# Half of the q-and-k squares on GpSimd, a score half ahead of the last norms, and loops of eight rounds instead of four

## The diff under test

The squares of the upper half (h = 1) are computed by GpSimd from the copy in SBUF instead of by ScalarE from PSUM, and ScalarE gives the bank back after the copy. TensorE's norms wait for both. The first half of the scores moves ahead of the last of the four norm groups. All engines' loops hold eight rounds: eight are written out ahead, and the loop runs 7 times.

```diff
+UNROLL = 8
...
         def periods(eng, body):
-            for n in range(4):
+            for n in range(UNROLL):
                 body(n)
-            with eng.Fori(1, LAST // 4) as s:
-                for u in range(4):
+            with eng.Fori(1, LAST // UNROLL) as s:
+                for u in range(UNROLL):
                     body((s, u))
...
 # GpSimd
+                def square(n, j):
+                    part = qk[:, 4 * j:4 * j + 4, 1, :]
+                    pool.wait_ge(ring_emptied, tile_done(n, "qk", 2 * j + 1))
+                    nc.gpsimd.tensor_tensor(sq[:, 4 * j:4 * j + 4, 1, :], part, part, ALU.mult).then_inc(squared, 1)
...
                 def period(n):
+                    if live(n, 0):
+                        for j in range(4):
+                            square(n, j)
                     if live(n, 1):
                         add_x(n, 0)
...
 # ScalarE, q_and_k
-                        nc.scalar.activation(qk[:, 4 * j:4 * j + 4, h, :], bank, ACT.Identity)
-                        nc.scalar.activation(sq[:, 4 * j:4 * j + 4, h, :], bank, ACT.Square
-                                             ).then_inc(ring_emptied, 1)
+                        copied = nc.scalar.activation(qk[:, 4 * j:4 * j + 4, h, :], bank, ACT.Identity)
+                        if h:
+                            copied.then_inc(ring_emptied, 1)
+                        else:
+                            nc.scalar.activation(sq[:, 4 * j:4 * j + 4, h, :], bank, ACT.Square
+                                                 ).then_inc(ring_emptied, 1)
...
 # TensorE, norms
-                    emptied(n, "qk", 2 * j + 1)
+                    emptied(n, "qk", 2 * j)
+                    wait(pe, squared, n, 4, j + 1)
...
 # TensorE, period
                         norms(n, 2)
+                        score(n, 0)
                         norms(n, 3)
-                        score(n, 0)
```

More of the change, by code:

```diff
@@ L338, in mix_phase @@
         u_done = sem("u_done")
+        squared = sem("squared")
         norm_full = sem("norm_full")
@@ L369, in at @@
             s, u = n
-            assert per * 4 + c > 0
-            return s * (4 * per) + (per * u + c)
+            assert per * UNROLL + c > 0
+            return s * (UNROLL * per) + (per * u + c)
         def wait(eng, sem_, n, per, c):
@@ L390, in tiles_before @@
             s, u = n
-            return s * (4 * len(RING)) + (tiles_before(40 + u, pos) - 40 * len(RING))
+            return s * (UNROLL * len(RING)) + (tiles_before(40 + u, pos) - 40 * len(RING))
         def tile_done(n, *tile):
@@ L406, in bank_freed @@
             value = tiles_before(spot // RING_LEN, spot % RING_LEN) + 1
-            return value if isinstance(n, int) else n[0] * (4 * len(RING)) + (value - 40 * len(RING))
+            return value if isinstance(n, int) else n[0] * (UNROLL * len(RING)) + (value - 40 * len(RING))
         def ring_bank(*tile):
@@ L458, in strip_of @@
                     s, u = n
-                    return s + (u + ahead) // B, (u + ahead) % B
+                    return s * (UNROLL // B) + (u + ahead) // B, (u + ahead) % B
                 def load_y(n, ahead):
@@ L487, in period @@
                 def period(n):
-                    u = n % 4 if isinstance(n, int) else n[1]
+                    u = (n if isinstance(n, int) else n[1]) % B
                     if u == 2 and live(n, 2):
@@ L497, in _ @@
                 load_y(0, 0)
-                for n in range(4):
+                for n in range(UNROLL):
                     period(n)
-                with sp.Fori(1, LAST // 4 - 1) as s:
-                    for u in range(4):
+                with sp.Fori(1, LAST // UNROLL - 1) as s:
+                    for u in range(UNROLL):
                         period((s, u))
-                for n in range(LAST - 4, LAST + 3):
+                for n in range(LAST - UNROLL, LAST + 3):
                     period(n)
@@ L555, in period @@
                         else:
-                            pool.wait_ge(coef_loaded, n[0] * 32 + (n[1] - 2) // B * 32 + 32)
+                            pool.wait_ge(coef_loaded, n[0] * (UNROLL // B * 32) + ((n[1] - 2) // B * 32 + 32))
                         for q in range(4):
```

## The program it belongs to

```python
# x: (4, 256, 256, 64); group norm, then a two-dimensional DCT -> x_dct
xb = x_dct.reshape(bs, C, hh, K, ww, K)                    # K = 8: blocks of 8x8
x_tri = jnp.transpose(xb, (0, 2, 4, 3, 5, 1)).reshape(bs, hh * ww, K * K, C)
q = _l2norm(split(x_tri @ Wq))                             # x / sqrt(sum of squares)
k = _l2norm(split(x_tri @ Wk))                             # 4 heads of 16 channels
v = split(x_tri @ Wv)
attn = softmax(jnp.einsum('bnhdm,bnhem->bnhde', q, k) * rescale)
x_low = (attn @ v) @ proj_w + proj_b                       # put back in place
h1 = gelu(conv3x3_depthwise(gelu(conv1x1(x_dct, c1a_w)), c1b_w))
x_conv = h1 + x_dct
x_high = gelu(conv1x1(x_conv, c2_w)) + x_conv
x_out = coef * x_low + (1.0 - coef) * x_high + x_dct
# inverse DCT in both directions, then added to x
```

## Baseline

| what | before |
|---|---|
| median of 3 runs | 4558.13 us (4554.15 to 4564.74) |
| the profiled execution, its own time | 4561.5 us |
| its span | 4559.8 us |
| TensorE, matmuls busy | 3830.7 us, 84% |
| VectorE busy | 2700.7 us, 59% |
| ScalarE busy | 2507.5 us, 55% |
| GpSimd busy | 1330.9 us, 29% |

### One profiled run, no edit

The page is one execution under the profiler, slowest core; times in us unless marked ns, Lnnn a source line. Parts: engine busy times, 40 slices in busy tenths (PEclk is TensorE's granted clock), DMA queues, the critical chain, the costliest instruction groups (busy, mean ns, idle before and its releaser), DMA issues. The chain is left out here.

```text
span 4559.8 us, 160482 instructions
## 1 busy us (share of the span) xinstructions
PE 3830.7 (84%) x69392; PEld 2444.1 (54%) x69392; DVE 2700.7 (59%) x3200; ACT 2507.5 (55%) x3977; POOL 1330.9 (29%) x869
## 2 busy tenths in 40 slices
PE   4779757888888888888888888888888888869998
PEld 2334335666566656665656656666656566533333
DVE  5665425666655666555666655666656666636666
ACT  2445435666566666566666656566666666622322
POOL 0000002434433434333434333333434343420000
PEclk9899878888898889898888888888898988889999
DMA  6576322222222222232222222222222222169999
GB/s 244 225 274 261 127 84 46 44 60 48 54 56 54 54 46 62 44 65 44 53 49 58 45 61 58 45 61 46 57 52 54 49 59 45 42 223 404 404 404 361
DMA packets 738225, 515.15 MB, mean 113 GB/s; under 512 B 610464, under 2 KB 612640, under 8 KB 727328
## 3 DMA queue, kind: packets, MB, share of 16 engines
q1 hardware_dynamic: 694048, 370.88, 29.6%
q10 hardware_dynamic: 34816, 67.12, 3.8%
q0 software_dynamic: 8704, 67.11, 3.6%
HBM read 303.19 MB, written 201.85 MB: 111 GB/s over the span
## 5 line engine op out<-in xcount | busy, mean ns | idle before, releaser
L700 DVE SCALAR_TENSOR_TENSOR psum<-m_h,m_tap_w,psum 128x1024 f32<-128x1024 f32 x1024 | 1314.6, 1284 | 29.4
L704 DVE TENSOR_SCALAR psum<-m_h,m_tap_w 128x1024 f32<-128x1024 f32 x128 | 164.1, 1282 | 1158.1 <-ACT m_xc L607 1158.1
L516 POOL TENSOR_TENSOR m_xc<-m_xc,m_xd 128x1024 f32<-128x1024 f32 x128 | 301.9, 2358 | 1124.6 <-ACT m_xc L607 1124.5
L524 POOL TENSOR_TENSOR m_hi<-m_hi,m_xc 128x1024 f32<-128x1024 f32 x128 | 303.4, 2370 | 756.8 <-ACT m_hi L570 756.8
L1042 PE MATMUL psum<-i_z_sb,i_idct_h 128*128 128x512 f32 x1024 | 457.2, 600 | 57.2 <-DMA i_z_sb<-z_dram 57.2
L274 PE MATMUL psum<-f_xn,f_dct_h 128*128 128x512 f32 x1024 | 448.4, 601 | 12.8 <-ACT f_xn L234 12.8
L843 PE MATMUL psum<-m_wqk,m_xd 64*128 64x128 f32 x4096 | 315.8, 297 | 125.9 <-ACT m_sq L599 125.9
L843 PEld LDWEIGHTS psum<-m_wqk,m_xd 64*128 64x128 f32 x4096 | 265.3, 198 | 285.0 <-ACT m_sq L599 236.2
L824 PE MATMUL psum<-m_dct_w,m_y_st 128*128 128x128 f32 x2560 | 333.8, 295 | 96.1 <-issue 61.7
L598 ACT ACTIVATE m_qk<-psum 128x512 f32<-128x512 f32 x512 | 307.3, 600 | 188.5 <-PE psum L843 188.5
L824 PEld LDWEIGHTS psum<-m_dct_w,m_y_st 128*128 128x128 f32 x2560 | 321.7, 209 | 103.6 <-issue 99.1
(11 more groups left out here) (86 smaller groups left out, 5863.0 us busy)
## 6 DMA issues: line engine op xcount, KB each, us to landing
m_y_st<-y_dram SPq DMA_DIRECT2D x256, 320.0 KB, 5.4
f_x_sb<-x POOLq DMA_DIRECT2D x32, 2048.0 KB, 15.4
y_dram<-f_y_sb SPq DMA_DIRECT2D x64, 1024.0 KB, 7.0
z_dram<-m_out SPq DMA_DIRECT2D x256, 256.0 KB, 3.9
i_z_sb<-z_dram SPq DMA_DIRECT2D x256, 256.0 KB, 8.8
i_x_sb<-x SPq DMA_DIRECT2D x128, 512.0 KB, 12.0
result<-i_o_sb ACTq DMA_DIRECT2D x128, 512.0 KB, 7.4
m_coef<-coef SPq DMA_DIRECT2D x32, 512.0 KB, 6.4
```

What stands on the lines that cost most here:

```text
L516: nc.gpsimd.tensor_tensor(part, part, rows_view(xd[par(n, 1)], 4 * i, 4), ALU.add).then_inc(p_done, 1)
L524: nc.gpsimd.tensor_tensor(part, part, xc[:, rows], ALU.add).then_inc(u_done, 1)
L700: nc.vector.scalar_tensor_tensor(out=conv_acc, in0=rows, scalar=tap_w[:, t:t + 1], in1=conv_acc, op0=ALU.mult, op1=ALU.add).then_inc(tap_s ...
```

## Forecast, written ahead of the run

ScalarE was taken to set the pace of the q-and-k stretch, the round then running through VectorE's taps, softmax and projection. 4558 - 70 (squares) - 58 (jumps) = 4430 us, taken as 4435 us, range 4390 to 4490 us.

## On the chip

The edit saved 3.3% of the run time.

| what | before | after |
|---|---|---|
| median | 4557.41 us, 4 runs (4554.15 to 4564.74) | 4406.54 us, 4 runs (4403.01 to 4413.17) |
| the profiled execution, its own time | 4561.5 us | 4407.47 us |
| its span | 4559.8 us | 4405.8 us |
| ScalarE busy | 2507.5 us | 2390.9 us |
| GpSimd busy | 1330.9 us | 1593.0 us |

The kernel is faster: the ratio is 0.9668, with a 95% interval from 0.9652 to 0.9685, so 151 us less (144 to 159). The forecast was 4435 us.

The account below looks back on a forecast made before the run.

Parts of the forecast that it names:

- ScalarE sets the pace of the q-and-k stretch: TensorE's second q-and-k group waits for a ScalarE square; the stretch ends with ScalarE's gelu, for which VectorE waited 15.85 us.
- 1.44 us: Q-and-k stretch, per round: two hand-overs waiting for both halves' banks and the last group each gain 0.48 us.
- the 0.3 us that the wait for GpSimd was to take back: Norms in each round: GpSimd's 1.27 us pass starts the first norms later, holding the next matmuls back by 0.3 us.
- 1.1 us: Q-and-k stretch: estimated net gain of about 1.1 us in each of 64 rounds from moving squares to GpSimd.
- the forecast's 70 us: Squares moved to GpSimd: about 1.1 us gained in each of 64 rounds, 70 us in all.
- eight jumps at 7.2 us: TensorE's loop jumps: idle time and a slow transform cost some 7.2 us each; eight fewer save 58 us.
- the last square costs nothing: End of the q-and-k stretch: the score half moved ahead of the last norms covers GpSimd's last square.
- a gain given back later in the round: Later in the round, VectorE and TensorE are nearly level and may absorb part: 4435 us taken instead of 4430 us.
- The way to slower that the forecast named: Slow GpSimd squares stall TensorE at the norms and instruction-supply idle only moves: about 4578 us; chance of slower 0.04.

## Looking back

### Why the prediction was right in its course and short in its size

The change took 151 us (144 to 159) off 4557 us; the forecast was a sum of 128 us, 4430 us, and named 4435 us, with a range from 4390 to 4490 us. The time, 4406.54 us, fell within it.

**The main cause has two parts of about equal size.** With the squares on GpSimd and loops of four rounds the kernel was 82 us faster (74 to 90); with loops of eight rounds and the squares left on ScalarE it was 86 us faster (78 to 94). The two traces, from first to last transform, are 74.6 and 71.3 us shorter, which nearly makes the 150.9 us of the whole change; the timed gains make 168 us, 17 us more than the whole. In the trace of the whole change the q-and-k stretches, summed over rounds 2 to 63, are 109 us shorter, and the rest of these rounds 42 us.

**Right: ScalarE sets the pace of the q-and-k stretch, and the end of this stretch sets the round.** From the first q-and-k group to the gelu it went from 12.06 to 10.61 us. The second and the third group each follow the one ahead of them 0.49 us sooner, the fourth does not, and the gelu follows the fourth 0.48 us sooner. A kernel in which ScalarE kept all squares and only gave the bank back before the square had 11.30 us there and was 48 us faster (35 to 62). So the gain of 1.45 us is the earlier hand-over of two banks, and the pass that the last group no longer has, as forecast: 1.44 us.

**Wrong: the 0.3 us that the wait for GpSimd was to take back.** The forecast took GpSimd's pass as 1.27 us, from an addition of two tensors of the same size; a square takes 1.04 us. The first norms start 1.12 us after the group ahead of them, where it was 1.09 us before, and the second wait for no square either. The third wait 0.45 us for GpSimd, but nothing on ScalarE's side hangs on that. So 1.45 us and not 1.1 us is what a plain round gains. That the forecast's 70 us is also what the q-and-k stretches gave with loops of four rounds, 70 us in rounds 2 to 63 of the trace, is luck: the 0.3 us too little in every round offsets the rounds of the next paragraph.

**Missed: rounds in which the squares gain nothing.** With loops of four rounds, TensorE stops once in each pass for 2.4 us (3.4 us with the squares on GpSimd) in the middle of the norms' small matmuls, waiting for no engine but, as shown below, for its instructions. This lies ahead of the last q-and-k group, so there TensorE sets the pace: with loops of four rounds the stretch was 14.5 us with all squares on ScalarE and 14.6 us with half of them on GpSimd. So of 1.45 us in 64 rounds, 93 us, 71 us are left in the other 49 rounds by this reading, beside 82 us timed (74 to 90) and 74.6 us in the trace.

**Too small: what the longer loops give.** The forecast counted eight jumps at 7.2 us, the idle time ahead of the transform and the slow transform behind it, 58 us; measured were 86 us. The jump itself was priced about right: the stretches around it were 5.9 us and 1.9 us too long, 7.8 us. Left out was the second term: with loops of eight rounds the long q-and-k stretches of the loop fell from 15 to 7, some 18 us. The trace of before had it, as idle time without a releaser ahead of the norms, 30.0 us in 15 waits, and the forecast did not count it. It is not part of a jump's price: with loops of sixteen rounds, four jumps fewer, the kernel gained 21 us more (some 9 to 33) and not the 43 us that the 86 us for eight jumps would make, and the long stretches stood at other places of the body. Loading the blend's coefficients does not make a round long by itself: every kernel loads them in every fourth round, the changed kernel at the third and the seventh place of its loop, and its stretch at the third place is 10.6 us in all seven passes. Why the long ones fall where they fall is not settled.

**Right in outcome, not for its reason: the last square costs nothing.** The forecast said that the score half, set ahead of the last norms, covers it. With the score half back behind the norms the time was the same, 4405.41 us beside 4406.54 us. TensorE then waited 119.1 us for GpSimd instead of 25.9 us, but its idle time without a releaser at the norms and scores was 99.9 us instead of 172.5 us. Most of the wait that the score half fills comes back as that idle time, and the rest is covered, since the norms' root starts only when VectorE has done four taps and the norm step, 6.50 us after the gelu began.

**Held in part: a gain given back later in the round.** The forecast took off 5 us for this. From the gelu to the next transform a plain round of the changed kernel, one with no jump behind it, takes 29.3 us instead of 28.8 us, which in the 56 plain rounds makes some 28 us; with either part of the change alone it is 28.9 to 29.0 us, so most of this comes only with both. VectorE's wait for the scaled scores is 97.1 us instead of 77.9 us, which would be 19 us of it; that this wait is the cause was not shown. The way to slower that the forecast named, a longer body that only moves idle time of instruction supply elsewhere, did not happen: TensorE's idle time without a releaser ahead of norms and scores was 86 us in the kernel before, 77 us with loops of eight rounds alone, 167 us with the squares and the score half alone, and 173 us with both. So it grew with the squares on GpSimd and the score half, mostly in place of the wait for the last square, which fell from 91.0 to 25.9 us. By these stretches the 151 us are made up, but for 4 us, of 93 us in the q-and-k stretches, 62 us at the jumps and some 20 us by fewer long stretches (their mean over all rounds is 0.30 us above the plain one instead of 0.61 us), less some 28 us given back.

**Open.** With TensorE's loop alone at eight rounds the kernel was 54 us faster (45 to 63) instead of 86 us (78 to 94), so by these times the jumps of the other engines cost the rest. The profiled executions of the two kernels are alike to 0.1 us from first to last transform, but one is the fastest run of its kernel and the other the slowest, so they do not speak against it, and where the other engines' jumps cost time is not shown.

### What to carry to other kernels

Where one engine empties the banks of another in turns, look at what each hand-over waits for: giving a bank back after the copy, ahead of any other reading, was worth 48 us here, where moving the work to an idle engine was worth 82 us. Idle time without a releaser is to be read at every place of a loop's body and not at the jump alone: a stop at the jump and one in a stream of small matmuls each cost the path what they last, but only where no other engine is later. A reordering that fills a wait can get much of that time back as idle time without a releaser, so look for both in the trace after.

### What the runs showed of the hardware

A jump back of TensorE's program costs, in one round of before and one of after, 4.1 to 4.7 us of idle time and then a slow transform, 7.1 to 7.25 us instead of 4.73 us. The granted clock shows why the transform is slow. The windows of before, over a jump, over the beginning of the transform behind it, and over a transform without a jump:

```profile
2087.60:2099.50 11.90, 7.17 (x45) 7.16 (x42) 5.26 (x5) 2.99 (x5) 6.24 (x5) 0.71 0.03 6
2092.30:2094.00 1.70, 1.65 (x7) 1.66 (x8) 0.70 (x1) 0.00 (x0) 1.62 (x2) 0.50 0.05 10
2036.00:2044.90 8.90, 8.90 (x52) 6.23 (x53) 5.93 (x5) 5.96 (x11) 6.93 (x6) 1.00 0.40 80
```

The mean is 0.71 of full speed over the jump, a mixture of the lower level (1.2 GHz) and the full one (2.4 GHz). At the beginning of the transform it is 0.50, the lower level, after TensorE had stood idle for 4.73 us; it is 1.00 where TensorE had been busy. The Trainium skill, "Runtime: NRT & Kernel Launch", section Instruction fetch mechanics, says that a taken branch whose target is not in the instruction memory's window stalls until the target is fetched. This trace agrees, with 4.73 us of idle time at the jump and none at the same place of the round without one.

TensorE also stood idle without a releaser inside streams of small matmuls: for 2.42 us up to 2213.47 us in one round of before, for 3.39 us in one with half of the squares on GpSimd and loops of four. The trace holds the packets by which instructions are loaded (queue and kind: packets, MB, share of 16 engines; before):

```profile
q8 instruction: 568, 9.31, 0.9%
```

They carry 16 KiB each. The one ahead of the end of the 2.42 us ran from 2210.69 to 2212.00 us, and TensorE went on 1.47 us later. Each of TensorE's 67 stops of over 0.6 us without a releaser in rounds 2 to 63 of before, jumps included, ends 1.2 to 2.6 us after such a packet (63 of them within 1.2 to 1.8 us, where a moment taken anywhere in these rounds lies in that window in 10% of cases); after, it is 1.2 to 2.3 us for all 111. So, by this timing, these stops are waits for instructions. The same section of the Trainium skill, Instruction fetch mechanics, calls the cost of crossing from one block of instructions to the next mostly hidden. The traces differ from it in the streams of small matmuls, by these 2.42 and 3.39 us.

The stops ahead of a q-and-k group came in rounds in which the coefficients are loaded: in that round of before the DMA share was 0.70 around the stop and 0.39 ahead of it. In all 15 of them in the kernel before, the packet that ends the stop starts only 7.5 to 8.0 us after the first group; at the third place of the changed kernel's loop, where the coefficients are loaded too and no stretch is long, a packet comes 1.7 to 2.7 us after it. No run took the coefficients' load away, so that it delays the packet is a guess.

GpSimd squares a 128x512 float32 tensor in 1.04 us, where adding two tensors of that size took 1.27 us, and multiplying two different ones, in the blend, 1.27 us too. So it is not the operation; whether it is the one operand read twice or the layout was not tried.
